# Latent attention inside a four-block cross-attention kernel: context values and one key stack made inside the single head, raw projections of the second half one unit earlier, last turning ahead of value products

### What is the reference?

```python
def L2(h_english, h_lojban, w_q, w_k, w_v, w_o, alpha):   # h_english: x (4, 256, 256), h_lojban: the context (4, 256, 256)
    q = einsum('blh,oh->blo', h_english, w_q); k = einsum('bsh,oh->bso', h_lojban, w_k)
    v = einsum('bsh,oh->bso', h_lojban, w_v)
    probs = softmax(einsum('blh,bsh->bls', q, k) / sqrt(h))
    return h_english + alpha * einsum('blh,oh->blo', einsum('bls,bsh->blh', probs, v), w_o)

def L3(x, latents, attention_mask, ...):                  # x: the context (4, 256, 256), latents: the output of L2
    NH, DH = 16, 16
    h = jnp.concatenate([x, latents], axis=1)             # 512 keys: 256 of the context, 256 latents
    q = (latents @ q_w + q_b).reshape(b, k_len, NH, DH)
    kv = (h @ kv_w + kv_b).reshape(b, p + k_len, NH, DH, 2)
    attn = jnp.einsum('bkhd,bnhd->bhkn', q, kv[..., 0]) / DH
    attn = softmax(jnp.where(full_mask, attn, -jnp.inf))
    attn_out = jnp.einsum('bhkn,bnhd->bkhd', attn, kv[..., 1]).reshape(b, k_len, H)
    out = rmsnorm(attn_out @ out_w + out_b + latents, postnorm_w)
    return gelu(out @ mlp_w1 + mlp_b1) @ mlp_w2 + mlp_b2 + latents
```

### Which lines change?

The context's last two value products (`v` 0,2 and 0,3) are made between the turning of the probabilities and the answers of the single head, and VectorE takes them before it adds the answers. The context key stack `kc` 1,0 stands where `v` 0,2 stood, between the two turnings of the new x, and ScalarE takes it after its copy of the new x. In the place of `v` 0,3 ahead of the first score stands the raw query `q` 1,0; the raw key, the stacks and the values of the second half each move one unit earlier, with other banks and other units of taking. At unit 15 the turning comes ahead of the value products `values(1, 2)` and `values(1, 3)`. No operation is added or taken away, and none changes its size.

```diff
     JOBS = [("v", 0, 0, 6, None, "before x"), ("v", 0, 1, 6, None, "before scores"),
             ("kc", 0, 0, 7, "act", "before turning"), ("kc", 0, 1, 0, "act", "before turning"),
-            ("v", 0, 2, 6, None, "before new x"),
-            ("q", 0, 0, 3, "dve", "first"), ("k", 0, 0, 2, "dve", "first"), ("qs", 0, 0, 7, "both", "first"),
-            ("kn", 0, 0, 1, "act", "first"), ("kn", 0, 1, 4, "dve", "first"), ("v", 0, 3, 6, "dve", "first"),
-            ("q", 1, 0, 4, "dve", 0), ("k", 1, 0, 5, "dve", 0), ("kc", 1, 0, 6, "act", 1),
-            ("qs", 1, 0, 7, "both", 2), ("kn", 1, 0, 6, "dve", 3), ("kc", 1, 1, 7, "act", 4),
-            ("kn", 1, 1, 6, "act", 5), ("v", 1, 0, 7, None, 6), ("v", 1, 1, 7, None, 6), ("v", 1, 2, 7, None, 7),
-            ("v", 1, 3, 7, "dve", 7)]
+            ("v", 0, 2, 6, None, "before answers"), ("v", 0, 3, 6, "dve", "before answers"),
+            ("kc", 1, 0, 7, "act", "before new x"),
+            ("q", 0, 0, 3, "dve", "first"), ("k", 0, 0, 2, "dve", "first"), ("qs", 0, 0, 6, "both", "first"),
+            ("kn", 0, 0, 1, "act", "first"), ("kn", 0, 1, 4, "dve", "first"), ("q", 1, 0, 5, "dve", "first"),
+            ("k", 1, 0, 7, "dve", 0), ("qs", 1, 0, 6, "both", 1), ("kn", 1, 0, 7, "dve", 2), ("kc", 1, 1, 6, "act", 3),
+            ("kn", 1, 1, 7, "act", 4), ("v", 1, 0, 6, None, 5), ("v", 1, 1, 6, None, 5), ("v", 1, 2, 6, None, 6),
+            ("v", 1, 3, 6, "dve", 6)]
...
-    LATER = {"act": {1: [named("q", 1, 0)], 2: [named("k", 1, 0), named("kc", 1, 0)], 3: jobs_at(2), 5: jobs_at(4), 6: jobs_at(5)},
-             "dve": {0: jobs_at("first")[-1:], 1: [named("q", 1, 0)], 2: [named("k", 1, 0)], 3: jobs_at(2), 4: jobs_at(3),
-                     8: jobs_at(7)}}
+    LATER = {"act": {0: jobs_at(0), 2: jobs_at(1), 4: jobs_at(3), 5: jobs_at(4)},
+             "dve": {0: [named("q", 1, 0)], 1: jobs_at(0), 2: jobs_at(1), 3: jobs_at(2), 7: jobs_at(6)}}
...
             if t == 0:
-                wait_freed(pe, named("v", 1, 3))
-                wait_bank(pe, 6)
+                wait_bank(pe, 6 + c)
...
-            if m >= 14:
-                values(1, 2 * (m - 14))
-                values(1, 2 * (m - 14) + 1)
+            if m == 14:
+                values(1, 0)
+                values(1, 1)
             turn(m)
+            if m == 15:
+                values(1, 2)
+                values(1, 3)
...
         turn(0)
         turn(1)
+        self.latent.make(pe, "before answers")
         pe.wait_ge(context.right_ready, 1)
...
         nc.scalar.copy(self.xT[:, :, 0:P], turned_x(0)).then_inc(self.first_copied, 1)
+        self.latent.take_act(act, "before new x")
...
         dve.wait_ge(self.weight_ready, 1)
+        self.latent.take_dve(dve, "before answers")
         for t in range(NT):
             dve.wait_ge(self.answered, t + 1)
```

### What does the profiler show before the change?

How to read it: one execution, slowest core, us unless ns; L and a number is a source line. 1 busy time by engine, 2 the same in 40 slices (tenths; PEclk the granted TensorE clock), 3 DMA queues, 4 the chain that set the end, 5 groups by cost and what they waited for, 6 DMA issues and landing times.

```text
span 305.1 us, 6715 instructions; the slowest of 8 cores (304.0 to 305.1 us)
## 1 busy us (share of the span) xinstructions
PE 286.2 (94%) x2356; PEld 256.2 (84%) x2356; DVE 209.3 (69%) x569; ACT 201.8 (66%) x541; POOL 154.7 (51%) x204
## 2 busy tenths in 40 slices
PE   7789999898799999999999999999999999998996
PEld 7567777687699999999888999999997887766585
DVE  0389999578877878877578778778756013688340
ACT  8489999557675666766386856766757335587652
POOL 8183990546869777788617678776392000000000
PEclk9999999999999999999999999999999999999999
DMA  5599556251678579786953687531034300000000
GB/s 147 126 290 321 200 206 197 84 166 43 208 218 265 209 200 311 228 208 210 280 201 52 227 218 272 179 99 34 3 139 118 159 0 0 2 0 2 2 0 18
DMA packets 10514, 44.55 MB, mean 146 GB/s; under 512 B 1137, under 2 KB 2161, under 8 KB 9202
## 3 DMA queue, kind: packets, MB, share of 16 engines
q1 hardware_dynamic: 7890, 29.98, 31.6%
q0 software_dynamic: 2448, 13.63, 14.7%
q10 hardware_dynamic: 144, 0.52, 0.6%
HBM read 44.00 MB, written 0.13 MB: 145 GB/s over the span
## 4 chain that ended last, share of the span: by engine, by line
PE 56%; POOL 15%; issue 9%; DVE 9%; ACT 7%; DMA 2%; SPq 0%; DVEq 0%; POOLq 0%; ACTq 0%
PE banks L1591 8%; PE banks L1707 5%; POOL wide_qkv L1364 5%; PE banks L1688 4%; PE banks L1650 4%; PE banks L1663 4%; POOL wide_qkv_last L1364 4%; PE banks L1260 4%; ACT gqa_Sm L977 4%; PE banks L1268 3%; PE banks L868 3%; DMA first_a<-in_first_a 2%; POOL wide_wo L1347 2%; PE banks L1674 2%; PE banks L560 2%
## 5 line engine op out<-in xcount | busy, mean ns | idle before, releaser
L1797 ACT ACTIVATE banks<-banks,wide_nmax 128x257 f32<-128x257 f32 x64 | 28.4, 444 | 41.1 <-DVE wide_nmax L1888 41.1
L1364 POOL TENSOR_TENSOR wide_qkv<-wide_qkv_full,wide_qkv 128x768 fp32r<-128x768 f32 x22 | 40.0, 1839 | 0.2
L1535 POOL TENSOR_TENSOR shared<-wide_v_full,shared 128x512 fp32r<-128x512 f32 x16 | 20.6, 1287 | 28.4 <-ACT shared L1790 28.4
L977 ACT ACTIVATE gqa_Sm<-gqa_Sm,gqa_nmax 128x256 f32<-128x256 f32 x64 | 31.9, 502 | 1.5 <-DVE gqa_nmax L1091 1.3
L1663 PE MATMUL banks<-shared 128*128 128x258 f32 x192 | 29.6, 286 | 2.7 <-DVE wide_Pr L1898 1.8
L1688 PE MATMUL banks<-shared 128*128 128x256 f32 x192 | 30.2, 293 | 0.0
L1898 DVE TENSOR_SCALAR wide_Pr<-banks,wide_rec 128x256 f32<-128x256 f32 x64 | 28.0, 480 | 1.1
L1663 PEld LDWEIGHTS banks<-shared 128*128 128x128 f32 x192 | 25.4, 189 | 4.0 <-DVE wide_Pr L1898 1.8
L1707 PE MATMUL banks<-wide_wo,wide_ctxT 128*128 128x256 f32 x192 | 25.9, 282 | 0.8 <-DVE wide_ctxT L1909 0.8
L1888 DVE TENSOR_REDUCE wide_nmax<-banks 128x1 f32<-128x257 f32 x64 | 24.5, 419 | 2.9 <-PE banks L1663 2.8
L1707 PEld LDWEIGHTS banks<-wide_wo,wide_ctxT 128*128 128x128 f32 x192 | 23.8, 188 | 1.9 <-DVE wide_ctxT L1909 1.2
(11 more groups left out here) (249 smaller groups left out, 756.5 us busy)
## 6 DMA issues: line engine op xcount, KB each, us to landing
wide_qkv_full<-in_qkv SPq DMA_DIRECT2D x16, 768.0 KB, 5.3
wide_qkv<-in_qkv POOLq DMA_DIRECT2D x11, 768.0 KB, 6.2
wide_wo_full<-in_wo SPq DMA_DIRECT2D x16, 256.0 KB, 4.2
wide_qkv_last<-in_qkv POOLq DMA_DIRECT2D x5, 768.0 KB, 5.1
value_rows<-in_bv SPq DMA_DIRECT2D x2, 1024.0 KB, 13.3
learned_value_rows<-in_bias_v SPq DMA_DIRECT2D x2, 1024.0 KB, 15.7
mlp_w<-in_w_fc SPq DMA_DIRECT2D x2, 1024.0 KB, 8.2
mlp_w<-in_mlp_w SPq DMA_DIRECT2D x2, 1024.0 KB, 7.9
```

The costliest lines, as they stand in the source:

```text
L977: nc.scalar.activation(Sm[:, m % SM, at], Sm[:, m % SM, at], ACT.Exp, bias=nmax[:, m % SM, x:x + 1], scale=-1.0, accum_out=sums[:, m // (2 ...
L1364: pool.tensor_tensor(self.qkv[g % self.QKV_RING][:, 1, piece], self.qkv_full[:, g % 2, piece], self.qkv[g % self.QKV_RING][:, 0, piece].bi ...
L1797: nc.scalar.activation(psS[:, n % RING, 0:self.KS], psS[:, n % RING, 0:self.KS], ACT.Exp, bias=self.nmax[:, n % 4:n % 4 + 1], accum_out=se ...
```

### How fast was the old version?

| what | value |
|---|---|
| device time, 3 runs | 306.69, 306.84, 307.69 us; median 306.84 |
| the profiled execution's own time, and its span | 306.91 us, 305.1 us |
| spans of the 8 cores | 304.0 to 305.1 us |
| TensorE / VectorE / ScalarE / GpSimd busy | 94% / 69% / 66% / 51% of the span |
| granted clock of TensorE from 253 to 290 us | 1.00 of full speed in every stretch |
| from 253 to 290 us, of 37.0 us: TensorE / VectorE / ScalarE busy | 34.21 / 23.05 / 24.19 us |
| TensorE busy from 276 to 279 us | 2.17 of 3.00 us |
| TensorE busy from 279 to 287.5 us | 8.50 of 8.50 us |
| exponentials of units 0, 3, 9 and 15 begin | 262.56, 268.26, 277.52, 285.38 us |
| one score, one turning, one pair of value products in the chain of waits | 0.23, 0.59, 0.57 us |

### What did the forecast say?

TensorE was taken to bound the stretch, busy 34.21 of 37.0 us, leaving 2.8 us to win. Level at unit 3, then -0.9 - 0.6 = -1.5 us, from 306.84 to 305.3 us, range 304.3 to 306.5 us.

### Faster or slower?

New time over old: 0.9928, so faster.

The changed kernel takes 304.72 us (median of 4 runs, 304.40 to 304.96) against 306.81 us before: a ratio of 0.9928, 95% interval 0.9915 to 0.9940, that is 2.1 us or 0.7% faster.

The account below looks back on a forecast made before the run.

Parts of the forecast that it names:

- Start: Single head: two value products ahead of the answers, where TensorE idles only about 0.17 us, start the first score about 0.75 us later.
- Level at unit 3: First units: the late start is recovered, so old and new are level by unit 3, near 268.2 us.
- The strongest rival: First units: ScalarE and VectorE set the pace, 0.75 us never recovered, a further wait; about 307.8 us; chance of slower 0.05.
- this term: Between the first two maxima: VectorE no longer writes the padded values, 0.67 us in the chain, but 0.35 us of raw query.
- Middle: Units after unit 3: fewer waits for a bank and for VectorE win 0.9 us in all, with ScalarE then the limit.
- The first reason: Middle: the turning that waited 0.39 us for the raw keys' bank no longer waits.
- The second reason: Middle: VectorE takes the last values (0.76 us) at unit 7, not 8; most of 0.83 us TensorE idle time goes.
- The pace of 1.2 us a unit: Middle: ScalarE, at about 1.2 us a unit, then limits the units.
- End: Last turning ahead of two value products of 0.57 us fills TensorE's 0.66 us wait for ScalarE's copy: 0.6 us won.
- It can win back only the 2.8 us in which TensorE idles: From 253 to 290 us: TensorE is busy 34.21 of 37.0 us, so only its 2.8 us of idle time can be won.

### Why the prediction held in its sum, and which of its steps failed

**The main cause.** The kernel became 2.1 us faster, and 1.78 us of that lie between the single head's first exponential and the last stage, the start of the output projection (exponentials and stages are timed from that first exponential). The prediction had added up to 1.5 us: level at unit 3, 0.9 in the middle, 0.6 at the end. The parts were run apart and add up: the part inside the single head alone makes this stretch 0.11 us shorter (37.88 to 37.77 us), the second half's parts a unit sooner and in other banks another 1.15 us (to 36.62), and the last turning ahead of the value products 0.52 us (to 36.10; alone, in the kernel before, 0.53). The largest share is thus that of the earlier units in their new banks. It takes both: the new banks at the old units give nothing (37.77 us), and the earlier units in the old banks only 0.24 us (37.53), as the raw query ahead of the first score then waits for its bank and the first exponential comes 0.90 us later. Of the 1.15 us, 0.85 show between the exponentials of units 3 and 5, which are 2.42 us apart with the earlier units and 3.27 without, in either set of banks.

**How the earlier units win it.** Up to exponential 3 all these orders are equal (16.19 to 16.31 us) but the one whose raw query waited for its bank (17.10). In the kernel before the chain of waits runs through VectorE and ScalarE alone from 261.8 to 267.7 us, so these two set the pace there. VectorE makes the low part of a raw query or key only when ScalarE has made the high part. In the kernel before (lines 516, 511, low parts of query and key; 533, the spread queries):

```profile
264.94 0.35 DVE L516 SCALAR_TENSOR_TENSOR latent_qparts<-banks,first_a,latent_qparts 128x128 fp32r<-128x128 f32 x1 [1.14 <-ACT latent_qparts L489]
...
267.14 0.48 DVE L511 SCALAR_TENSOR_TENSOR latent_kparts<-banks,first_a,latent_kparts 128x256 fp32r<-128x256 f32 x1 [0.64 <-ACT latent_kparts L486]
...
268.26 0.69 DVE L533 CAST latent_Qz<-banks 64x512 fp32r<-64x512 f32 x1
...
270.20 0.68 DVE L530 CAST latent_Kst<-banks 128x512 fp32r<-128x512 f32 x1
```

and in the changed one (515, 510, 532), the last line in both being the taking of a key stack (530, 529):

```profile
262.90 0.35 DVE L515 SCALAR_TENSOR_TENSOR latent_qparts<-banks,first_a,latent_qparts 128x128 fp32r<-128x128 f32 x1
...
264.95 0.48 DVE L510 SCALAR_TENSOR_TENSOR latent_kparts<-banks,first_a,latent_kparts 128x256 fp32r<-128x256 f32 x1 [1.09 <-ACT latent_kparts L485]
...
266.67 0.69 DVE L532 CAST latent_Qz<-banks 64x512 fp32r<-64x512 f32 x1
...
268.01 0.69 DVE L529 CAST latent_Kst<-banks 128x512 fp32r<-128x512 f32 x1
```

Before, VectorE waited 1.14 and 0.64 us for ScalarE's two high parts, and the spread queries, 0.69 us, came at 268.26, behind the maximum of unit 3. With the query ready ahead of the first score, VectorE waits once, 1.09 us, and the 0.69 us of idle time that this frees hold the spread queries, at 266.67. Between the maxima of units 3 and 5 VectorE therefore takes one thing, the key stack at 268.01, where it took two before, the spread queries at 268.26 and the key stack at 270.20. The trace shows this order; that the earlier units in their banks give 1.15 us was measured, but how much falls to the query alone was not separated, so this account of the 1.15 us is argued from the trace.

**Start: the first score 0.75 us later; wrong in size, 0.47 us.** The prediction put two value products, 0.86 us, ahead of the answers and let the 0.17 us in which TensorE was seen idle there hide a part of them. But the wait had cost more than it showed. Timeline, before and after (2093, 2095 the answers, 454 the value products):

```profile
254.03 1.97 PE L2093 MATMUL banks<-one_right,one_PT 128*128 128x256 f32 x8 [0.17 <-ACT one_PT L2115]
```

```profile
253.69 1.03 PE L454 MATMUL banks<-l_w,first_a 128*128 128x256 f32 x4
...
254.56 1.89 PE L2095 MATMUL banks<-one_right,one_PT 128*128 128x256 f32 x8
```

Matmuls that follow without a wait overlap in the records: the answers now begin at 254.56, 0.16 us before the value products ahead of them end at 254.72. Before, the wait had taken this overlap too, and the eight matmuls themselves took 1.97 us and not 1.89. So 0.24 us more than the 0.17 were hidden, and 0.86 - 0.17 - 0.24 = 0.45 us is what remained: the answers end at 256.45 and not at 256.00. Where the last 0.08 us of the 0.24 come from stays open.

**"Level at unit 3": right**, -0.12 us at exponential 3. The strongest rival said that the late start is never recovered as VectorE and ScalarE set the pace of the first units. They did set it, and it was recovered all the same, because it was their load that changed. With the single head's part alone exponential 1 is already level (11.80 us against 11.89): VectorE no longer writes padded values, 0.67 us in the chain, between the first two maxima, and this term alone was enough. The changed kernel gets there later: exponential 1 comes at 12.87 us, behind the high part of the raw key on ScalarE, and only exponential 3 is level. The rival's total of 307.8 us was not covered by what it named: 306.84 + 0.75 - 0.6 is 307.0 us, and the further wait that fills the rest had no price.

**Middle, -0.9 us: right in direction, near in size (-1.13 us from exponential 3 to 9), and the two reasons given for it failed; that the sum came out was in part luck.** The first reason was the turning that waited 0.39 us for the raw key's bank. With the new banks alone that wait is gone and nothing is won: 0.54 us of waiting for VectorE's maximum appear at the next score, and the stretch takes 37.77 us with either set of banks. The second reason was the taking of the last values at unit 7 instead of 8, by which most of 0.83 us of idle time should go. The idle time there grew to 1.22 us, the waits before 275.01, 275.95 and 277.22 us. With the new values put back to unit 8 the stretch is only 0.13 us longer. VectorE had to wait 1.26 us for them at unit 7, and two maxima instead of one stood behind; this gave back nearly all that the earlier value products had gained. What won the middle instead is the earlier query, key and stacks: without the earlier values 1.02 of the 1.15 us are left. The pace of 1.2 us a unit that the prediction took from ScalarE was reached from unit 3 to 5 (1.21 us), where VectorE had no pause either; from 5 to 9 it was 1.43 us. The Trainium skill says in "PSUM — Partial Sum Buffer", section "Engine vs sequencer instructions", that the queues of ScalarE and VectorE are strict FIFO; the trace agrees, as the maximum of unit 8 (274.26) starts only behind the value taking (273.59) although its score had been made by 271.2 us and VectorE idled 1.26 us from 272.3 us on.

**End, -0.6 us: right**, -0.52 us. The last turning now stands ahead of two value products. The wait of 0.66 us for ScalarE's copy is gone; the value products (0.57 us in the chain) took its place beside the copy.

**"It can win back only the 2.8 us in which TensorE idles": the bound was not broken, but the reason for it was wrong.** The windows view of the stretch, before and after (start and end, length, then the busy time of TensorE, weight loads, VectorE, ScalarE and GpSimd, clock, DMA share, GB/s):

```profile
251.94:289.82 37.88, 35.09 (x308) 26.14 (x306) 23.44 (x61) 24.77 (x64) 0.00 (x0) 1.00 0.01 1
```

```profile
251.94:288.04 36.10, 33.79 (x308) 26.24 (x306) 23.35 (x61) 25.13 (x64) 0.00 (x0) 1.00 0.00 1
```

With the same 308 matmuls TensorE's busy time fell from 35.09 to 33.79 us, by 1.30 us, and its idle time from 2.79 to 2.31, by 0.48 us. Nearly three quarters of the gain were booked as busy time before.

**What stays open.** The measured times differ by 2.1 us, the stretch by 1.78. The partial variants, too, are 0.1 to 0.6 us faster by their whole-kernel ratios than by their stretches (the last turning alone: 0.7 us by the ratio, 0.53 in the stretch; the single head's part alone: 0.5 and 0.11). No variant changes anything ahead of the stretch or behind it; where it starts differs by about 1.2 us between the cores of one profile, 250.7 to 251.9 us in both kernels. The rest was not traced to a cause.

### What carries over to other kernels?

Taking away a wait can only move it: the turning's 0.40 us for a bank became 0.54 us at the next score, because VectorE set the pace of that unit. Ask first which engine paces a unit, and give that engine, not the waiting one, less to do or fewer handovers.

An engine that takes its work in program order stops all that stands behind a late product. Taking the values a unit sooner moved that stop onto one more maximum and won 0.13 us, not the greater part of 0.83. A last producer step should stand ahead of independent work, so that its copy is hidden (0.52 us here). And work that moves forward needs a bank that its neighbour doesn't hold: one shared bank ahead of the first score cost 0.90 us.

### What did the runs show of the hardware that was not expected?

TensorE's busy time is not a fixed cost of its instructions: equal sets of 308 matmuls read 35.09 and 33.79 us at the full clock. The single records are nearly as long in both (a turning's matmul 281 and 280 ns, a score's 476 and 475 ns), so most of the difference is in how far they overlap: a matmul that starts late, but before the one ahead has ended, lengthens the busy time and shows no idle time. The Trainium skill says in "Perfetto Trace Analysis", section "Identifying the Most-Contended Engine", that matmul busy time is not a good measure of how close a kernel is to roofline, because pipelined matmuls look smaller in the trace. This case agrees, with its 1.30 us.

The stretch is repeated very exactly: the eight cores of one profile differ by at most 0.07 us at its end, where they differ by about 1.2 us at its start (250.7 to 251.9 us in the two profiles). Changes of 0.1 us can be read from it that the whole kernel's times, with intervals of about 0.4 to 0.6 us to either side, can't show.
